# The first token group and the query norms of a LayerNorm, attention and ternary feed-forward kernel in another order

**Trace summary.** The page is one execution under the profiler, slowest core; times in us unless marked ns, Lnnn a source line. Parts: engine busy times, 40 slices in busy tenths (PEclk is TensorE's granted clock), DMA queues, the critical chain, the costliest instruction groups (busy, mean ns, idle before and its releaser), DMA issues.

```text
span 2038.7 us, 45568 instructions; the slowest of 8 cores (2025.3 to 2038.7 us)
## 1 busy us (share of the span) xinstructions
PE 1907.0 (94%) x16068; PEld 721.9 (35%) x16068; DVE 1043.8 (51%) x2069; ACT 1526.1 (75%) x1768; POOL 120.4 (6%) x178
## 2 busy tenths in 40 slices
PE   3999999999989999968999999999999999999995
PEld 1444444444433444423333333323332233332232
DVE  3565656656477888825757553433333333222325
ACT  1545555555424555577999999999999999999992
POOL 1101010110000000010000000000000000000000
PEclk8999999999999999988999999999999999999998
DMA  9898777777534666662333333233233333233221
GB/s 226 229 246 228 218 229 246 242 229 223 169 131 137 204 205 199 197 163 67 109 109 96 105 125 104 85 120 115 92 99 108 115 115 94 95 115 105 73 84 63
DMA packets 153635, 301.38 MB, mean 148 GB/s; under 512 B 16580, under 2 KB 69828, under 8 KB 150856
## 3 DMA queue, kind: packets, MB, share of 16 engines
q1 hardware_dynamic: 123208, 205.66, 32.8%
q0 software_dynamic: 30208, 92.81, 16.1%
HBM read 248.07 MB, written 58.74 MB: 150 GB/s over the span
## 4 chain that ended last, share of the span: by engine, by line
PE 59%; ACT 16%; DVE 8%; issue 8%; DMA 8%; DVEq 0%; ACTq 0%; POOL 0%; SPq 0%; POOLq 0%
ACT Pb L946 13%; PE psS L703 12%; PE pb L671 11%; PE pb L726 10%; PE pb L773 9%; DMA gt<-WfT 6%; PE pb L581 4%; PE pb L739 4%; PE psS L553 3%; PE pb L755 2%; DVE bst L969 2%; DVE pa L995 1%; ACT kab L849 1%; PE psS L538 1%; PE pb L569 1%
## 5 line engine op out<-in xcount | busy, mean ns | idle before, releaser
L946 ACT ACTIVATE Pb<-psS,bias 128x1024 bf16<-128x1024 f32 (+1 forms) x1056 | 1070.5, 1115 | 43.4 <-PE psS L705 41.0
L703 PE MATMUL psS<-Q_sb,Kr 64*128 64x512 bf16 (+11 forms) x1280 | 403.4, 343 | 32.9 <-ACT Pb L946 29.7
L705 PE MATMUL psS<-Q_sb,Kr 64*128 64x512 bf16 (+11 forms) x1280 | 406.7, 346 | 0.0
L726 PE MATMUL pb<-Pb,Vr 128*32 128x512 bf16 (+12 forms) x5120 | 327.0, 345 | 1.6 <-DVE ua L1173 1.3
L773 PE MATMUL pb<-Tp,hcol 128*128 128x512 fp8e4 x1024 | 301.1, 385 | 0.0
L703 PEld LDWEIGHTS psS<-Q_sb,Kr 64*128 64x128 bf16 x1280 | 103.5, 93 | 450.1 <-issue 450.1
L581 PE MATMUL pb<-Wv_sb,xnT 128*128 128x512 bf16 x1024 | 237.8, 386 | 13.9 <-DMA Wv_sb<-Wv 13.9
L553 PE MATMUL psS<-xnT,Wk_sb 128*128 128x512 bf16 x1024 | 234.8, 383 | 3.8 <-ACT kab L849 2.4
L1283 DVE TENSOR_TENSOR Pb<-Pb,masks 128x128 bf16<-128x128 bf16 (+1 forms) x288 | 60.2, 215 | 341.4 <-ACT Pb L946 339.3
L671 PE MATMUL pb<-xoT,wft 128*128 128x512 bf16 x1024 | 226.3, 379 | 1.6 <-ACT kab L849 1.6
L739 PE MATMUL pb<-Pb,ones_b 128*32 128x512 bf16 (+13 forms) x2560 | 209.4, 340 | 0.0
(11 more groups left out here) (121 smaller groups left out, 1680.6 us busy)
## 6 DMA issues: line engine op xcount, KB each, us to landing
Kr<-K_dram SPq DMA_DIRECT2D x160, 256.0 KB, 2.9
Vr<-V_dram SPq DMA_DIRECT2D x160, 256.0 KB, 3.6
xt<-x_kv SPq DMA_DIRECT2D x64, 512.0 KB, 6.3
tab<-tabk SPq DMA_DIRECT2D x16, 1024.0 KB, 7.6
gt<-WfT POOLq DMA_DIRECT2D x32, 512.0 KB, 8.3
K_dram<-kr SPq DMA_DIRECT2D x64, 256.0 KB, 4.2
V_dram<-Vst SPq DMA_DIRECT2D x32, 512.0 KB, 8.2
gt<-WpT POOLq DMA_DIRECT2D x32, 512.0 KB, 6.8
```

The lines of the kernel that those rows point to most:

```text
L703: e.matmul(b[:, off:off + width], Kr[0:64, k0:k0 + 128], Q_sb[0:64, qc + q0:qc + q0 + width], start=True, stop=True, skip_group_check=True)
L705: mm = e.matmul(b[:, 512 + off:512 + off + width], Kr[64:128, k0:k0 + 128], Q_sb[64:128, qc + q0:qc + q0 + width], start=True, stop=True, ...
L726: e.matmul(cv[c:c + 32, q0:q0 + width], Vr[:, v0_ + c:v0_ + c + 32], P[:, 512 * h + off:512 * h + off + width], start=first, stop=last, ti ...
L946: e.activation(out=Pb[n % NP][:].rearrange("p (h t) -> p h t", h=2)[:, :, 0:w], in_=psS[n % 2][:].rearrange("p (h t) -> p h t", h=2)[:, :, ...
```

**Starting point.**

| | before |
|---|---|
| time, median of 3 runs | 2041.57 us (2041.54 to 2045.3) |
| profiled execution, span of its slowest core (core 3) | 2038.7 us |
| span of its fastest core (core 5) | 2025.3 us |
| TensorE (PE) busy | 1907.0 us, 94% of the span |
| ScalarE (ACT) busy | 1526.1 us, 75% |
| VectorE (DVE) busy | 1043.8 us, 51% |
| core 3, 0 to 20 us: PE busy, granted clock | 3.47 us, 1.00 |
| core 3, 20 to 40 us: PE busy, granted clock | 5.57 us, 0.80 |
| core 3, 40 to 62 us: PE busy, granted clock | 21.14 us, 0.88 |

**Reference program.**

```python
def _L0_attn_ref(x, Wq, bq, Wk, bk, Wv, bv, Wo, bo):
    Q = x @ Wq + bq
    K = x @ Wk + bk
    V = x @ Wv + bv
    Q, K = _rope_pair(Q, K)          # even and odd columns turned by sin and cos
    # 16 heads of 64, causal
    scores = jnp.einsum('bhqd,bhkd->bhqk', Q, K)
    attn = jax.nn.softmax(jnp.where(causal, -jnp.inf, scores) / sqrt(64), axis=-1)
    ctx = jnp.einsum('bhqk,bhkd->bhqd', attn, V)
    return ctx @ Wo + bo

def _L0_ffn_ref(x, W_fc, ln_w, ln_b, W_proj):
    h = jnp.einsum('btd,hd->bth', x, absmean(W_fc))      # weights rounded to -1, 0, 1
    h = layernorm(jax.nn.gelu(h, approximate=False), ln_w, ln_b)
    return jnp.einsum('bth,dh->btd', h, absmean(W_proj))

x = L0_attn_x                        # [2, 8192, 1024] float32
xn = _layernorm(x)
x = x + _L0_attn_ref(xn, ...) * _silu(_L0_ffn_ref(xn, ...))
```

**Change tried.** Each row tile of the first group goes through statistics, logarithm, exponential and normalisation by itself, after one logarithm on ScalarE whose result is not used. The first group then runs four key projections, one pair of norms, the four value products of the first half of the columns, and the four of the second half, each of the latter behind a transposition of the second group; the other groups keep their order. The key weights lie in DRAM as four quarters and the value weights as two halves, in long rows per partition, and are loaded in that order, keys first. The loads of the third group and the four sums of absolute values of the first group are moved accordingly, and the first rotation table comes in two halves. Among the query projections, each norm stands one half projection later.

```diff
--- before.py
+++ after.py
@@ -114,8 +114,8 @@
-    Wk_p = inp("Wk_p", [D, D])
-    Wv = inp("Wv", [D, D])
+    Wk_p = inp("Wk_p", [4, 128, 2 * D])
+    Wv = inp("Wv", [2, 128, 4 * D])
     Wo = inp("Wo", [D, D])
...
@@ -368,6 +372,9 @@
             src = tabk[t] if t < NG else tabq[t - NG]
             e.dma_start(out=tab[t % 2][:], in_=src).then_inc(q_tab[t % 2], 16)
 
+        def load_tab0_rest():
+            e.dma_start(out=tab[0][:, 2048:], in_=tabk[0][:, 2048:]).then_inc(q_tab[0], 16)
+
         def store_k(g, p):
             n = 4 * g + p
             e.wait_ge(s_rope, n + 1)
@@ -376,24 +383,32 @@
 
         def store_v(g, j):
             c = 4 * g + 2 * j
-            e.wait_ge(s_vev, 8 * g + 4 * j + 4)
+            e.wait_ge(s_vev, 8 * g + 4 * j + 4 if g else 6 + 2 * j)
             e.dma_start(out=V_dram.rearrange("q p (c v) -> p q c v", v=128)[:, :, c:c + 2, :],
                         in_=Vst[j][:].rearrange("p (q c v) -> p q c v", q=8, c=2)).then_inc(q_vo[j], 16)
 
         for sub in range(4):
             load_x(0, sub)
         e.dma_start(out=bkc[:], in_=bk_c).then_inc(q_bk, 16)
-        load_tab(0)
+        e.dma_start(out=ind[:], in_=ind_i).then_inc(q_ind, 16)
+        e.dma_start(out=tab[0][:, 0:2048], in_=tabk[0][:, 0:2048]).then_inc(q_t0, 16)
+        load_tab0_rest()
         for sub in range(4):
             load_x(1, sub)
         load_tab(1)
-        e.dma_start(out=ind[:], in_=ind_i).then_inc(q_ind, 16)
         e.dma_start(out=bqc[:], in_=bq_c).then_inc(q_const, 16)
         e.dma_start(out=bvc[:], in_=bv_c).then_inc(q_const, 16)
         e.dma_start(out=lnwc[:], in_=lnw_i).then_inc(q_const, 16)
         e.dma_start(out=lnbc[:], in_=lnb_i).then_inc(q_const, 16)
         e.dma_start(out=masks[:], in_=mask_i).then_inc(q_const, 16)
-        for g in range(NG):
+        for p in range(4):
+            store_k(0, p)
+        for sub in range(4):
+            load_x(2, sub)
+        load_tab(2)
+        store_v(0, 0)
+        store_v(0, 1)
+        for g in range(1, NG):
             store_k(g, 0)
             if g + 2 < NG:
                 load_x(g + 2, 0)
@@ -458,10 +473,9 @@
         wv = lambda w: w.rearrange("(c p) n -> p c n", p=128)
         wsv = lambda w: w[:].rearrange("p (c n) -> p c n", c=8)
         for p in range(4):
-            e.dma_start(out=wsv(Wk_sb)[:, :, 256 * p:256 * (p + 1)],
-                        in_=wv(Wk_p)[:, :, 256 * p:256 * (p + 1)]).then_inc(q_wk[p], 16)
-            if p == 0:
-                e.dma_start(out=wsv(Wv_sb), in_=wv(Wv)).then_inc(q_wv, 16)
+            e.dma_start(out=Wk_sb[:, 2 * D * p:2 * D * (p + 1)], in_=Wk_p[p]).then_inc(q_wk[p], 16)
+        for half in range(2):
+            e.dma_start(out=Wv_sb[:, 4 * D * half:4 * D * (half + 1)], in_=Wv[half]).then_inc(q_wv[half], 16)
...
@@ -549,38 +563,48 @@
                 e.wait_ge(s_kev, 2 * u)
             for ab, bank in ((0, kA), (1, kB)):
                 for fc in range(8):
-                    c = fc * D + 256 * p + 128 * ab
+                    c = 2 * D * p + 256 * fc + 128 * ab
                     mm = e.matmul(bank, Wk_sb[:, c:c + 128], xnT[g % 2][:, fc * 512:(fc + 1) * 512],
                                   start=(fc == 0), stop=(fc == 7))
             mm.then_inc(s_k, 1)
 
-        def project_q(s, p):
+        def project_q(s, p, ab):
             u = NK + 4 * s + p
             banks = (kA, kB) if u % 2 == 0 else (v0[:], v1[:])
-            if u == NK:
-                e.wait_ge(s_xo, NG)
-                e.wait_ge(q_wq, 16)
-            if u == NK + 1:
-                e.wait_ge(s_vev, 8 * NG)
-            e.wait_ge(s_kev, 2 * u if u == NK else 2 * (u - 1))
-            for ab in range(2):
-                for fc in range(8):
-                    c = fc * D + 256 * p + 128 * ab
-                    mm = e.matmul(banks[ab], Wq_sb[:, c:c + 128], xoT3[:, fc, 512 * s:512 * (s + 1)],
-                                  start=(fc == 0), stop=(fc == 7))
-            mm.then_inc(s_k, 1)
+            if ab == 0:
+                if u == NK:
+                    e.wait_ge(s_xo, NG)
+                    e.wait_ge(q_wq, 16)
+                if u == NK + 1:
+                    e.wait_ge(s_vev, 8 * NG)
+                e.wait_ge(s_kev, 2 * u if u == NK else 2 * (u - 1))
+            for fc in range(8):
+                c = fc * D + 256 * p + 128 * ab
+                mm = e.matmul(banks[ab], Wq_sb[:, c:c + 128], xoT3[:, fc, 512 * s:512 * (s + 1)],
+                              start=(fc == 0), stop=(fc == 7))
+            if ab:
+                mm.then_inc(s_k, 1)
 
         def project_v(g, sub):
             v = 4 * g + sub
-            if v == 0:
-                e.wait_ge(q_wv, 16)
-            if v:
-                e.wait_ge(s_vev, 2 * v)
+            e.wait_ge(s_vev, 2 * v)
             for fc in range(8):
                 for half, bank in ((0, v0), (1, v1)):
                     mm = e.matmul(bank[:], xnT[g % 2][:, fc * 512 + sub * 128:fc * 512 + (sub + 1) * 128],
-                                  Wv_sb[:, fc * D + 512 * half:fc * D + 512 * (half + 1)],
+                                  Wv_sb[:, 4 * D * half + 512 * fc:4 * D * half + 512 * (fc + 1)],
                                   start=(fc == 0), stop=(fc == 7))
+            mm.then_inc(s_v, 2)
+
+        def project_first_v(i):
+            half, sub = divmod(i, 4)
+            if sub == 0:
+                e.wait_ge(q_wv[half], 16)
+            if i >= 2:
+                e.wait_ge(s_vev, i - 1)
+            for fc in range(8):
+                mm = e.matmul((v0, v1)[i % 2][:], xnT[0][:, fc * 512 + sub * 128:fc * 512 + (sub + 1) * 128],
+                              Wv_sb[:, 4 * D * half + 512 * fc:4 * D * half + 512 * (fc + 1)],
+                              start=(fc == 0), stop=(fc == 7))
             mm.then_inc(s_v, 1)
 
         def norms(u, bank):
@@ -599,11 +623,18 @@
 
         for sub in range(4):
             transpose_x(0, sub)
-        for g in range(NG):
+        for p in range(4):
+            project_k(0, p)
+        norms(0, ku)
+        for i in range(4):
+            project_first_v(i)
+        for sub in range(4):
+            transpose_x(1, sub)
+            project_first_v(4 + sub)
+        for g in range(1, NG):
             more = g + 1 < NG
             project_k(g, 0)
-            if g:
-                norms(4 * g - 2, ku)
+            norms(4 * g - 2, ku)
             project_v(g, 0)
             project_k(g, 1)
             if more:
@@ -612,8 +643,7 @@
             if more:
                 transpose_x(g + 1, 1)
             project_k(g, 2)
-            if g:
-                e.wait_ge(s_uk, 2 * g)
+            e.wait_ge(s_uk, 2 * g)
             norms(4 * g, ku)
             if more:
                 transpose_x(g + 1, 2)
@@ -625,15 +655,16 @@
         for s in range(4):
             for p in range(4):
                 u = NK + 4 * s + p
-                project_q(s, p)
+                project_q(s, p, 0)
+                if s and p == 1:
+                    norms(u - 3, qu)
+                elif p == 3:
+                    if s:
+                        e.wait_ge(s_uq, 2 * s)
+                    norms(u - 3, qu)
+                project_q(s, p, 1)
                 if u == NK:
                     norms(NK - 2, ku)
-                elif p == 0:
-                    norms(u - 2, qu)
-                elif p == 2:
-                    if s:
-                        e.wait_ge(s_uq, 2 * s)
-                    norms(u - 2, qu)
                 if s == 1 and p == 0:
                     e.wait_ge(s_gd, 1)
                     e.wait_ge(s_uk, 2 * NG)
@@ -833,6 +864,15 @@
             e.wait_ge(s_lnv, g + 1)
             e.activation(out=rst[g % 2][:], in_=lnv[:], func=AF.Exp, scale=-0.5).then_inc(s_rst, 1)
 
+        def first_rstd(sub):
+            done_ln, done_rst = (s_ln0, s_rs0) if sub < 3 else (s_lnv, s_rst)
+            e.wait_ge(s_mv, sub + 1)
+            e.activation(out=lnv[:, sub:sub + 1], in_=mv[0][:, 2 * sub + 1:2 * sub + 2], func=AF.Ln,
+                         bias=epscol[:]).then_inc(done_ln, 1)
+            e.wait_ge(done_ln, sub % 3 + 1)
...
@@ -851,25 +891,44 @@
 
         def copy_v(g, sub):
             v = 4 * g + sub
-            e.wait_ge(s_v, v + 1)
-            if sub % 2 == 0 and g >= 1:
+            e.wait_ge(s_v, 2 * v + 2)
+            if sub % 2 == 0:
                 e.wait_ge(q_vo[sub // 2], 16 * g)
             for half, bank in ((0, v0), (1, v1)):
                 dst = Vst[sub // 2][:].rearrange("p (q c d) -> p q c d", q=8, c=2)
                 e.copy(out=dst[:, 4 * half:4 * half + 4, sub % 2, :],
                        in_=bank[:].rearrange("p (q d) -> p q d", q=4)).then_inc(s_vev, 1)
 
+        def copy_first_v(i):
+            half, sub = divmod(i, 4)
+            e.wait_ge(s_v, i + 1)
+            dst = Vst[sub // 2][:].rearrange("p (q c d) -> p q c d", q=8, c=2)
+            e.copy(out=dst[:, 4 * half:4 * half + 4, sub % 2, :],
```

(67 more changed lines are left out.)

**Effect.** Slower: a run takes 1.2% more time than it did.

| | before | after |
|---|---|---|
| time, median of 4 runs each | 2041.72 us (2041.54 to 2045.3) | 2071.28 us (2048.59 to 2078.64) |
| ratio, after to before | | 1.0115, 95% interval 1.0079 to 1.0152 |
| time and span of the profiled execution | span 2038.7 us | 2064.59 us, span 2063.1 us (core 6) |
| spans of the cores | 2025.3 to 2038.7 us | 2039.2 to 2063.1 us |
| PE busy | 1907.0 us, 94% | 1896.8 us, 92% |

The change makes the kernel slower. The forecast was 2031.5 us with a range of 2024 to 2039. The same changed kernel, measured again later on another chip beside the kernel before, had a ratio of 1.0056 (1.0015 to 1.0097, experiment 5). The ratios in this text are formed over executions in the faster of the chip's two states, with an interval of their own, and need not equal the ratio of the two medians, which is 1.0145 here.

What follows compares the result with a forecast made beforehand. The prediction took the first group to be bound by its loads and later work by TensorE. It summed 7 - 2 + 5 = 10 us of gain to 2031.5 us, range 2024 to 2039 us.

Steps and rivals of the forecast that it cites:

- The first key projection: First group: after tile-by-tile normalisation it starts near 16.5 us instead of 21.68; not worth its 5 us alone.
- The last value half: First group: with long rows and no competing third-group rows, the last value weights land at 50 to 52 us.
- The failed step: First group: after the last weights only 10 to 13 us of work, ending at 62 to 64 us, gaining about 7.
- Part was to be given back in the second group: Second group: ScalarE's four sums in a row, two with late-requested tiles, delay key copies; 2 us lost.
- The query norms: Later query projections: nearly all of 6.9 us of waits for the squares goes by norms half a projection later; 5 us counted.
- The strongest way to a slower kernel: Second group: TensorE stops over 10 us, value weights land no earlier than 57 us; near 2045 us; slower had chance 0.07.

Runs made afterwards that it cites:

- experiment 5: The changed kernel once more, no edit, beside the kernel before in the same rounds on another chip: ratio 1.0056 (1.0015 to 1.0097).

**Why the prediction was wrong.**

The main cause: in the changed kernel TensorE stands still for 18.1 us (18.1 to 19.9 us on the eight cores) in the first group, waiting for the second group's normalised rows, and for 9.0 us (4.2 to 9.0) in the second group, waiting for a copy of ScalarE. The kernel before had one long stop in these two groups, of 13.9 us, for its value weights. The first new stop needs two things together: long weight rows, which hold back everything on SyncE's queue, and an order of work on VectorE that puts the second group's statistics behind a wait for that queue. The second one comes from the order of work on ScalarE. With the order of the two engines mended in two places, and all the rest of the change kept, the ratio to the kernel before went from 1.0056 (1.0015 to 1.0097) to 0.9946 (0.9920 to 0.9972) on the same chip.

1. **The first key projection was put at 16.5 us, 5 us earlier. It started at 24.06 us.** The forecast normalised tile by tile but kept the landing times of the old trace. With the long weight rows the last row tile came at 17.45 us instead of 11.49. From there to the key projection it was 6.6 us, where 5 were put. With short rows put back alone the tile came at 11.81 us and was normalised, transposed and copied 6.4 us later, but then the first key quarter was late and the projection started at 22.72 us. Tile by tile pays only if the tiles and the weights both come in time.

2. **The last value half was put at 50 to 52 us.** It landed by about 42 us: the later of the two loads was issued at 4.8 us, and the longest took 37.6 us. With short rows the longest took 51.5 us. Long rows did move the weights faster, more than was counted on, and this error is on the side of a faster kernel.

3. **The failed step: "Behind it stand only four half products and four transpositions."** That made the weights the only thing the first group waited for, and gave an end at 62 to 64 us, 7 us earlier. It was 82.3 us, 12.5 us later than the 69.8 us of the kernel before. The work itself took 11.5 us from the first transposition on, inside the 10 to 13 us forecast; what was left out is what the transpositions wait for. They belong to the second group and need its rows loaded, its statistics and its normalisation. In the new order these stand on VectorE behind all four rotations, the third of which waits for the first key store. The store's data were ready at 34.8 us; SyncE was held until 43.5 us in the issue of the 8 KB load of the masks, and the store landed at 56.8 us, 0.2 us after the masks and 1.0 us after a table asked for at 21.2 us. So the store was as late as all of SyncE's queue. How much of that the place of the masks cost is open, since no run altered the order of SyncE's requests. Moving the statistics and two normalisations ahead of the third rotation, with nothing else altered, brought the transposition from 70.8 to 56.4 us, the stop to 5.2 us and the ratio to 0.9980 (0.9958 to 1.0002). Putting the short rows back, with VectorE's order left, cut the stop to 6.0 us and gave 0.9983 (0.9972 to 0.9995). Either of the two links, cut alone, takes two thirds of this stop away; the stop of the second group stayed in both, with 7.3 and 5.6 us.

4. **Why SyncE was slow.** Between 10 and 45 us the weight queue and SyncE's queue moved 961 and 967 packets in the changed kernel, 4.56 and 2.48 MB; with short rows 5,002 and 2,278 packets, 3.02 and 4.58 MB. The page "DMA: Bandwidth & Descriptors" of the Trainium skill, in its section "Queues, rings and completion order", says that each DMA engine takes turns between its queues packet by packet. The trace with long rows agrees, one to one. With short rows the profile counts 2.2 weight packets to one of SyncE's, so there the turns are not seen in the packets counted here; why is open. The long rows did not add bandwidth (201 GB/s in that stretch against 230 before); they gave the weights a larger share of it, and the rows of the tokens paid.

5. **Part was to be given back in the second group: 2 us.** The mechanism was right and the size off: it was 9.0 us, and 6.5 us in the second measurement. ScalarE does four sums in a row, and the last two need tiles that are requested only when the first two are done and take 9 to 10 us to land. With two of the sums 30 us earlier the stop was gone and the ratio 1.0007 (0.9987 to 1.0028), an interval that overlaps the changed kernel's 1.0015 to 1.0097, so its worth in time is not shown by itself.

6. **A cost that was not seen.** Four key projections in a row need the same two banks, so each of the last three waits 1.5 us for ScalarE's copies, 4.6 us in all. In the old order the value products between them left no such wait.

7. **The query norms: 5 us.** This step held, with a size somewhat larger than put. In the kernel before with the norms moved alone, the waits fell from 10.3 to 3.0 us, and the ratio was 0.9969 (0.9943 to 0.9995), which is 6.3 us of 2041, with an interval from 1 to 12 us. The 6.9 us the forecast started from were only the waits up to 600 us.

8. **The strongest way to a slower kernel** that the forecast named was a stop of more than 10 us in the second group, from the third group's late requests and the blocked ScalarE, and weights that land no earlier than 57 us, with 2045 us. The blocked ScalarE was right, with 4.2 to 9.0 us; the weights were early, and the larger stop was not in it. That it lies on the measured side is in part luck.

What the new order of the first group is worth once its stops are gone is about nothing: with both waits cut down the last group's rows are ready at 510.2 us against 510.8 before, and the ratio of 0.9946 (0.9920 to 0.9972) cannot be told from the 0.9969 (0.9943 to 0.9995) of the norms alone. The DMA engines are full until about 50 us in the changed kernel and 66 us in the one before, and the packet counts above show that a larger share for one queue was a smaller one for the other.

**What to carry to other kernels.**

When a stage is reordered, follow every consumer in it back through each engine's own queue. An engine that does its work in order turns any wait in front into a wait of its own: here a 17.9 us wait for a store stood in front of statistics that did not need it. Where the DMA engines are full, do not change the row length of one stream without asking whose share it takes. Look at what stands in a queue ahead of a store that somebody waits for: here tables, constants and masks did, and to ask for them later is the next thing to try, which no run here did. Put a burst of small jobs whose inputs are double buffered where their engine is idle, since each pair after the first waits for a whole transfer.

**What the runs showed of the hardware.**

- With long rows on the weight queue the two queues moved packet for packet, and the share of each went with the size of its packets: 961 to 967, 972 to 977, 986 to 988 and 960 to 956 packets from 10 to 45 us in four kernels with long rows, and 4.55 to 4.64 MB for the weights against 2.43 to 2.56 MB for SyncE's queue. With short rows it was 5,002 to 2,278 packets, and 3.02 to 4.58 MB.
- Issuing a DMA can block the engine that issues it. With some 6 MB asked for before it, SyncE took 13.33 us for the 8 KB load of the masks (12.86 us in the second measurement), and with short rows, after the same requests, 0.43 us. How much has to be outstanding for that, no run shows.
- After the stop of 18 us TensorE ran at the lower of its two clock levels, 1.2 GHz: eight matmuls of a half product took 3.62 us at 71.63 us, and 1.89 us at 80.57 us. The mean granted clock from 62 to 84 us was 0.67 of full speed. So the stop cost more than its own length.
